# The 3x3 offset convolution of the first attention, computed on high and low parts in fp32r

### What is the reference?

```python
def _L1_conv_ref(x, Wq, Wk, Wv, off_w, off_b, attn_w, attn_b, Wo):   # x = layer norm of the image
    v = jnp.einsum('oc,nchw->nohw', Wv, x)
    offsets = _conv2d(x, off_w, off_b)                    # 3x3, 64 -> 144 channels
    aw = jax.nn.sigmoid(_conv2d(x, attn_w, attn_b))       # 3x3, 64 -> 72 channels
    ...
    sampled = corner(y0, x0, wy0 * wx0) + corner(y0, x1, wy0 * wx1) + corner(y1, x0, wy1 * wx0) + corner(y1, x1, wy1 * wx1)
    head_out = jnp.einsum('nhckxy,nhkxy->nhcxy', sampled, aw)
    return jnp.einsum('oc,nchw->nohw', Wo, head_out)
```

### What was edited?

`HaloParts` takes the place of `HaloSlots`. VectorE splits the normalised pixels into a high part (the low 12 bits of the float cleared) and the rest, both are turned together, and `xs` holds the high parts of a slot on partitions 0 to 63 and the low parts of the same slot on 64 to 127. ScalarE alone copies the 12 turned rows; VectorE and ScalarE each fill a part of the edges. The weights of each tap are turned onto both halves of the partitions, ScalarE reads them to SBUF, and VectorE splits them into `packed`: per tap 216 high columns and 216 low ones. Each slot is nine fp32r matmuls of 432 moving columns, and VectorE adds the bias to one half and then the other half to it, slot by slot. V still uses fp32 and 64 columns. The buffers of the layer norm's squares, the pixel parts and the unsplit weights now lie in `offsets`.

```diff
@@ @@
+class HaloParts:
+    PIECE = BX
+    READY = 3
+    def __init__(self, st, xn, ident, parts=None):
+        self.xn, self.ident = xn, ident
+        self.parts = parts or [st.sb(f"halo_parts{n}", [P, BX, 2, C]) for n in range(2)]
+        self.xs = st.sb("halo_slots", [P, HI, HJ, P])
+        self.ps = [st.ps(f"halo_turn{n}", [P, 2 * BANK]) for n in range(2)]
+        self.zeroed, self.high, self.split, self.turned = (st.sem(f"halo_{n}") for n in ("zeroed", "high", "split", "turned"))
+        self.copied = [st.sem(f"halo_copied{n}") for n in range(2)]
+        self.rows = st.sem("halo_rows")
+        self.ready = st.sem("halo_ready")
+    def pool(self, pool):
+        for edge in (self.xs[:, 0], self.xs[:, HI - 1], self.xs[:, 1:HI - 1, 0], self.xs[:, 1:HI - 1, HJ - 1]):
+            pool.memset(edge, 0.0).then_inc(self.zeroed, 1)
+    def tensor(self, pe):
+        for i in range(BY):
+            pe.wait_ge(self.split, i + 1)
+            if i >= 2:
+                pe.wait_ge(self.copied[i % 2], i // 2)
+            for j in range(BX):
+                mm = pe.transpose(self.ps[i % 2][:, j * P:(j + 1) * P], self.parts[i % 2][:, j].rearrange("p q c -> p (q c)"), self.ident[:])
+            mm.then_inc(self.turned, 1)
+    def _own_row(self, eng, copy, i):
+        eng.wait_ge(self.turned, i + 1)
+        flat = self.xs[:, i + 1, 1:1 + BX].rearrange("p j n -> p (j n)")
+        copy(flat.bitcast(F32R), self.ps[i % 2][:, 0:BX * P]).then_inc(self.copied[i % 2], 1)
+    def _edge_row(self, copy, dst, src, to, of):
+        v = self.xs[:, :, 1:1 + BX].rearrange("p i j (b Y X) -> p i j b Y X", b=B, Y=NY)
+        for b in range(B):
+            last = copy(v[:, dst, :, b, to].rearrange("p j Y X -> p j (Y X)").bitcast(F32R), v[:, src, :, b, of].rearrange("p j Y X -> p j (Y X)"))
+        return last
+    def _edge_col(self, copy, dst, src, to, of):
+        v = self.xs[:].rearrange("p i j (b X) -> p i j b X", X=NX)
+        return copy(v[:, :, dst, :, to].bitcast(F32R), v[:, :, src, :, of])
+    def scalar(self, act):
+        copy = lambda out, in_: act.activation(out, in_, ACT.Copy)
+        act.wait_ge(self.zeroed, 4)
+        for i in range(BY):
+            self._own_row(act, copy, i)
+        for copied in self.copied:
+            act.wait_ge(copied, BY // 2)
+        self._edge_row(copy, 0, HI - 2, slice(1, NY), slice(0, NY - 1)).then_inc(self.rows, 1)
+        act.wait_ge(self.rows, 2)
+        self._edge_col(copy, 0, HJ - 2, slice(1, NX), slice(0, NX - 1)).then_inc(self.ready, 1)
+    def vector(self, dve, ln=None):
+        for i in range(BY):
+            if ln:
+                dve.wait_ge(ln.ready, ln.slots_ready((i + 1) * BX))
+            if i >= 2:
+                dve.wait_ge(self.turned, i - 1)
+            x, part = self.xn[:, i * BX:(i + 1) * BX], self.parts[i % 2]
+            high_part(dve, part[:, :, 0], x).then_inc(self.high, 1)
+            dve.wait_ge(self.high, i + 1)
+            dve.tensor_tensor(part[:, :, 1], x, part[:, :, 0], ALU.subtract).then_inc(self.split, 1)
+        copy = lambda out, in_: dve.tensor_copy(out, in_)
+        for copied in self.copied:
+            dve.wait_ge(copied, BY // 2)
+        self._edge_row(copy, HI - 1, 1, slice(0, NY - 1), slice(1, NY)).then_inc(self.rows, 1)
+        dve.wait_ge(self.rows, 2)
+        self._edge_col(copy, HJ - 1, 1, slice(0, NX - 1), slice(1, NX)).then_inc(self.ready, 1)
+        dve.sem_inc(self.ready, 1)
+    def taps(self, i, j, slots=1):
+        return [self.xs[:, i + y, j + x:j + x + slots, :].rearrange("p j n -> p (j n)") for y in range(3) for x in range(3)]
...
-            ln = LayerNorm(st, X, xn, 1e-6)
-            halo = HaloSlots(st, xn, ident)
+            spare, taken = off[:].rearrange("p s o -> p (s o)"), 0
+
+            def lend(*dims):
+                nonlocal taken
+                flat = spare[:, taken:taken + int(np.prod(dims))]
+                taken += int(np.prod(dims))
+                names = "abcd"[:len(dims)]
+                return flat.rearrange(f"p ({' '.join(names)}) -> p {' '.join(names)}", **dict(zip(names, dims)))
+
+            ln = LayerNorm(st, X, xn, 1e-6, lend(2, LNP, C))
+            halo = HaloParts(st, xn, ident, [lend(BX, 2, C) for n in range(2)])
+            whole, mask = lend(9, NOFF), lend(9, NOFF)
             v = st.sb("v", [P, S, C])
-            off_w = st.sb("off_w", [HK, 2, C * 9])
-            att_w = st.sb("att_w", [HK, C * 9])
+            off_w, att_w = lend(2, C * 9)[0:HK], lend(C * 9)[0:HK]
             wv = st.sb("wv", [C, C])
-            pair_w = st.sb("pair_w", [P, 3, NOFF])
+            packed = st.sb("packed", [P, 9, 2, NOFF])
             wv_t = st.sb("wv_t", [P, C])
-            last_w = st.sb("last_w", [P, 3, NOFF])
...
-                for y in range(3):
-                    for x in range(3):
-                        rows = slice(C, P) if x == 1 else slice(0, C)
-                        col = NOFF if x == 2 else 0
-                        tap = slice(y * 3 + x, C * 9, 9)
+                for k in range(9):
+                    tap = slice(k, C * 9, 9)
+                    for rows in (slice(0, C), slice(C, P)):
                         for n, w in enumerate((off_w[:, 0, tap], off_w[:, 1, tap], att_w[:, tap])):
-                            mm = pe.matmul(ps_o[y][rows, col + n * HK:col + (n + 1) * HK], w, ident[0:HK, 0:HK], start=True, stop=True)
-                pe.matmul(ps_b[C:P, NOFF:NOFF + C], wv[:], ident[0:C, 0:C], start=True, stop=True)
-                pe.matmul(ps_b[0:C, NOFF:NOFF + C], wo[:], ident[0:C, 0:C], start=True, stop=True)
+                            pe.matmul(w_banks[k // 2][rows, (k % 2 * 3 + n) * HK:(k % 2 * 3 + n + 1) * HK], w, ident[0:HK, 0:HK], start=True, stop=True)
+                for rows in (slice(0, C), slice(C, P)):
+                    pe.matmul(ps_b[rows, NOFF:NOFF + C], wv[:], ident[0:C, 0:C], start=True, stop=True)
+                pe.matmul(ps_b[0:C, NOFF + C:NOFF + 2 * C], wo[:], ident[0:C, 0:C], start=True, stop=True)
                 pe.matmul(ps_b[:, 0:NOFF], ones[0:1, :], bias_row[:], start=True, stop=True).then_inc(s["w_turned"], 1)
-                halo.tensor(pe, ln)
-                pe.wait_ge(halo.ready, HaloSlots.READY)
-                pe.wait_ge(s["w_ready"], 3)
+                pe.wait_ge(s["w_read"], 1)
+                halo.tensor(pe)
+                pe.wait_ge(halo.ready, HaloParts.READY)
+                pe.wait_ge(s["w_ready"], 2)
+                pe.wait_ge(s["w_split"], 3)
                 for n in range(S):
                     i, j = divmod(n, BX)
                     m, k = divmod(n, CH)
-                    if n % 2 == 0 and n >= 6:
-                        pe.wait_ge(s["off"], n // 2 - 2)
+                    if n >= 3:
+                        pe.wait_ge(s["off"], n - 2)
                     taps = halo.taps(i, j)
-                    bank = ps_o[n // 2 % 3][:, n % 2 * NOFF:(n % 2 + 1) * NOFF]
-                    for y in range(3):
-                        pe.matmul(bank, taps[y][0], pair_w[:, y], start=(y == 0), stop=False)
-                    for y in range(3):
-                        mm = pe.matmul(bank, taps[y][1], last_w[:, y], start=False, stop=(y == 2))
-                    if n % 2:
-                        mm.then_inc(s["conv"], 1)
+                    for k9, rows in enumerate(taps):
+                        mm = pe.matmul(ps_o[n % 3][:, 0:2 * NOFF], rows.bitcast(F32R), packed[:, k9].rearrange("p a o -> p (a o)").bitcast(F32R),
+                                       start=(k9 == 0), stop=(k9 == 8))
+                    mm.then_inc(s["conv"], 1)
                     if k == 0 and m >= 2:
                         pe.wait_ge(s["v"], m - 1)
-                    mm = pe.matmul(halo.ps[m % 2][:, k * C:(k + 1) * C], taps[1][0], wv_t[:], start=True, stop=True)
+                    mm = pe.matmul(halo.ps[m % 2][:, k * C:(k + 1) * C], taps[4], wv_t[:], start=True, stop=True)
                     if k == CH - 1:
                         mm.then_inc(s["v_made"], 1)
...
-                act.wait_ge(s["w_zero"], 3)
-                for y in range(3):
-                    act.activation(pair_w[:, y], ps_o[y][:, 0:NOFF], ACT.Copy)
-                    last = act.activation(last_w[0:C, y], ps_o[y][0:C, NOFF:2 * NOFF], ACT.Copy)
-                last.then_inc(s["w_ready"], 1)
-                act.activation(wv_t[C:P], ps_b[C:P, NOFF:NOFF + C], ACT.Copy).then_inc(s["w_ready"], 1)
-                act.activation(wo_t[:], ps_b[0:C, NOFF:NOFF + C], ACT.Copy)
+                for n in range(5):
+                    m = min(2, 9 - 2 * n)
+                    last = act.activation(whole[:, 2 * n:2 * n + m].rearrange("p k o -> p (k o)"), w_banks[n][:, 0:m * NOFF], ACT.Copy)
+                last.then_inc(s["w_read"], 1)
+                act.activation(wv_t[:], ps_b[:, NOFF:NOFF + C], ACT.Copy)
+                act.activation(wo_t[:], ps_b[0:C, NOFF + C:NOFF + 2 * C], ACT.Copy).then_inc(s["w_ready"], 1)
```

(32 more changed lines are left out.)

### What did one profiled run look like?

One profiled execution on the slowest core, in us unless ns is written; L12 is line 12 of the kernel. 1 busy time (PEld: TensorE's weight loads), 2 busy tenths in 40 slices (PEclk: granted clock), 3 DMA queues, 4 the chain that ended last, 5 costly groups with the idle time before them and its releaser, 6 DMA issues. The chain is left out here.

```text
span 3816.3 us, 35587 instructions
## 1 busy us (share of the span) xinstructions
PE 2486.0 (65%) x13568; PEld 1899.2 (50%) x13568; DVE 2332.5 (61%) x2895; ACT 809.5 (21%) x1347; POOL 1685.5 (44%) x1499
## 2 busy tenths in 40 slices
PE   2868996980667889925577777786922555455541
PEld 2757995980333579912254545555312444344441
DVE  5992887120799678843466666664054666666656
ACT  1341553002233145500011111112100111111110
POOL 2000002000788511127677777751037777777730
PEclk7986998995889989957688888887955555555555
DMA  1000000005000011123233343331013333333321
GB/s 28 1 1 10 1 1 11 1 9 63 9 0 0 1 37 34 42 73 105 86 99 108 108 117 111 110 93 28 1 58 101 103 102 102 102 102 102 101 54 25
DMA packets 129052, 213.77 MB, mean 56 GB/s; under 512 B 47102, under 2 KB 83350, under 8 KB 128135
## 3 DMA queue, kind: packets, MB, share of 16 engines
q0 software_dynamic: 62208, 169.95, 15.3%
q1 hardware_dynamic: 66695, 41.81, 5.1%
HBM read 184.97 MB, written 26.69 MB: 55 GB/s over the span
## 5 line engine op out<-in xcount | busy, mean ns | idle before, releaser
L1918 POOL DMA_INDIRECT l3g_rows<-l_table,l_index x648 | 627.8, 969 | 196.9 <-issue 195.9
L1918 POOL DMA_INDIRECT l2f_rows<-l_table,l_index x648 | 617.9, 954 | 197.2 <-issue 189.6
L1968 PE MATMUL l2f_ps_sampled<-l2f_rows,ident 128*128 128x512 f32 (+1 forms) x1152 | 417.5, 523 | 179.0 <-DVEq L1980 146.1
L1648 POOL TENSOR_TENSOR l1w_point<-l1w_hat_x,l1w_hat_a 128x1296 f32<-128x1296 f32 x100 | 291.5, 2951 | 350.8 <-ACT l1w_hat_x L1609 234.2
L1968 PEld LDWEIGHTS l2f_ps_sampled<-l2f_rows,ident 128*128 128x128 f32 x1152 | 214.5, 222 | 385.9 <-issue 199.3
L1693 PE MATMUL l1w_ps_acc<-l1w_part,ident 128*128 128x384 f32 x600 | 236.5, 542 | 200.2 <-DVE l1w_part L1668 200.2
L1936 DVE TENSOR_TENSOR l2f_rows<-l2f_rows,l2f_ps_near_weight 128x2304 f32<-128x2304 f32 x72 | 183.8, 2553 | 268.4 <-DMA l2f_rows<-l_table,l_index 266.8
L1942 DVE TENSOR_REDUCE l3g_sampled<-l3g_rows 128x576 f32<-128x2304 f32 x72 | 293.3, 4073 | 2.5
L1693 PEld LDWEIGHTS l1w_ps_acc<-l1w_part,ident 128*128 128x128 f32 x600 | 118.0, 208 | 318.5 <-DVE l1w_part L1668 223.5
L2215 PE MATMUL l3g_ps_turn<-ident,l3g_sampled 128*128 128x128 f32 (+1 forms) x360 | 95.2, 430 | 214.2 <-DVE l3g_sampled L1942 214.2
L2223 PE MATMUL l3g_ps_out<-l_taps_w,l3g_sampled_t 128*128 128x64 f32 (+1 forms) x720 | 186.2, 431 | 61.3 <-ACT l3g_sampled_t L2261 61.3
(11 more groups left out here) (533 smaller groups left out, 5161.3 us busy)
## 6 DMA issues: line engine op xcount, KB each, us to landing
l2f_rows<-l_table,l_index POOLq DMA_INDIRECT x648
l3g_rows<-l_table,l_index POOLq DMA_INDIRECT x648
l_table<-l2x_xp SPq DMA_DIRECT2D x24, 320.0 KB
l_table<-late_xn SPq DMA_DIRECT2D x24, 320.0 KB
l1w_v_halo<-v_image SPq DMA_DIRECT2D x16, 320.0 KB
l_table<-l1f_next_zeros SPq DMA_DIRECT2D x4, 648.0 KB
load_x_channels<-in_x SPq DMA_DIRECT2D x4, 576.0 KB
v_image<-l1a_v SPq DMA_DIRECT2D x16, 144.0 KB
```

The costliest lines, as they stand in the source:

```text
L1648: pool.tensor_tensor(point[n % 2][:], hat_x[e][:], hat_a[(q * N + d) % 2][:], ALU.mult).then_inc(s["point"], 1)
L1918: pool.indirect_dma_start(out=self.rows[s % NBUF][:, k], out_offset=None, in_=self.table, in_offset=bass.IndirectOffsetOnAxis(ap=self.inde ...
L1968: mm = pe.matmul(out, self.ident[:], self.gather.rows[n][:, points, q * C:(q + 1) * C], start=(q == 0), stop=(q == CORNERS - 1))
```

### How long did it take before?

| what | us |
|---|---|
| median of the runs | 3813.66 |
| the profiled execution: its time / its span | 3818.27 / 3816.3 |
| first matmul of the offset convolution, its last one | 672.1, 847.1 |
| start of stage l1a (first instruction of VectorE), of its layer norm's last product | 617.34, 648.94 |
| VectorE's bias sum of two slots, 128x432, x36 | 21.9 in all, 0.607 each |
| VectorE's wait for the convolution, x36 | 157.6 |
| loading the pixels as fp32 weights (line 1525), mean of one | 0.193 |
| first sampling sum of stage l1w | 970.3 |

### What was predicted before the run?

TensorE was taken to bound the kernel in the convolution: 32 us less there, 5 us more preparation, so 27 us less, 3787 us, between 3777 and 3799; faster by over 0.2% 0.93, within 0.2% 0.03, slower 0.04.

### What happened to the run time?

The edit saved 0.74% of the run time.

The changed kernel takes 3784.72 us (median of four runs, 3783.45 to 3788.6) against 3813.11 us before (median of four, 3809.26 to 3818.27): ratio 0.9926, 95% interval 0.9909 to 0.9944, 28.4 us less. The spans of the two profiled executions lie further apart, 3816.3 and 3781.4 us, since the profiled run of before was the longest of its runs; the attention's stage already starts 2.8 us earlier in the profile after (614.54 against 617.34 us), ahead of everything that was changed. In all the profiles of this document that start lies between 614.54 and 621.45 us. So what follows counts from the start of the stage.

What follows compares the result with a forecast made beforehand.

Steps and rivals of the forecast that it cites:

- the price of a moving column in fp32r: Convolution: nine fp32r matmuls of 432 columns at 0.197 us replace six fp32 ones; slot 2.42 to 1.97 us, 32 us less.
- The convolution counts in full for the end: TensorE never pauses in the convolution and V's store and reload follow the last slot, so every microsecond counts in full.
- The feared case: Convolution: fp32r pixel loads, 0.19 us each, not hidden behind columns; slot 3.7 us, whole about 3910 us; slower given 0.04.
- VectorE's two sums: Convolution: two sums of 216 columns take about 0.9 us together, under the slot's 1.97, and stay hidden.
- The preparation: From the layer norm's end to the first convolution matmul, 22 us before; with all its changes it grows by 5 us.
- ScalarE's squares later, behind twice the weight turns: Preparation: doubled weight turns hold up ScalarE's squares by about 3 us.
- VectorE's split of the weights: Preparation: VectorE splits 1944 weight columns in three passes, some 5.5 to 6 us, before the first pixels are turned.
- pixel rows turned and copied, behind the layer norm or the split: Preparation: pixel splitting, some 0.9 us a row, runs at about the pace of the turns.
- edges of the halo: Preparation: cheaper edges, 128 partitions at a time on two engines, give 2 to 3 us back.

### Why was the prediction right, and where one of its terms was off?

**The cause of the gain is the price of a moving column in fp32r, and it was forecast right.** Splitting pixels and weights in high and low parts makes TensorE stream 3888 columns a slot in place of 1296, but at 0.48 ns each in place of 1.7 (the time from a slot's first matmul to V's, over its columns). The slot fell from 2.42 us to 1.99, where 1.97 was forecast from the kernel's own fp32r matmuls of 288 and 512 columns; within a slot the starts of the matmuls of 432 columns stand 0.197 us apart, the forecast figure. The convolution fell from 176.0 us to 144.0: 32 us less, as forecast, but 1.6 of them are luck. In the profiled execution of before the first slot ran at a granted clock of 0.59 and took 3.99 us, and in that of the changed kernel every slot ran at 1.00; the slots themselves make 30.7 us. With the same nine wide matmuls in plain fp32, and nothing else changed, a slot took 6.75 us and the kernel 4129.06 us, 344 us more than the changed one.

**The convolution counts in full for the end.** This was argued from VectorE's waits and from V's store and reload, which start behind the last slot, and it held within 3.3 us. Three kernels differ from the changed one only in this loop: plain fp32 matmuls, the halves added up in PSUM by matmuls of 216 columns, and the high weight columns alone. Their time from the first matmul to the reduction moved by +342.8, +19.0 and -53.4 us, and the kernels' time by +344.3, +18.7 and -50.1. The start of the stage, ahead of every change, lies up to 6.9 us apart in these profiles, so a rest of 3.3 us says nothing.

**Loads of the pixels stay hidden.** The feared case, 0.19 us of load on top of each matmul, did not come: a matmul of 432 columns and its load took 0.197 us together. The length of a load's record is not its price: with matmuls of 216 columns the pairs stood 0.112 us apart. But a pair is not free either. With the two halves as separate matmuls of 216 columns added up in PSUM, each cost these 0.112 us, so that two of them took 0.027 us more than one of 432, and the kernel took 3803.47 us. So of the 28.4 us, 9.6 to 11.3 (3813.11 or 3814.79, the medians of before beside the two sets of runs, less 3803.47) are there without the wide matmuls, and the other 18.7 or so come from the wide matmul, in which one load of the pixels serves both halves, and which VectorE's second sum pays for. Whether it is the load that is saved or a fixed part of every matmul, no run separates. The Trainium skill, in "TensorE: Matmul & The Clock Gate", section "LDWEIGHTS (loading the stationary operand)", gives a load's time as its columns over 1.2, in nanoseconds; the estimate for 128 columns by that page is 107 ns. The trace agrees in kind: matmuls of 216 columns, each with a load of 128, stood 0.107 to 0.114 us apart, most of them 0.112; that the load sets this distance is not shown.

**VectorE's two sums are hidden.** The forecast put them at 0.9 us a slot; they took 0.8 us from the first's start to the second's end, and VectorE waited 1.19 us more for each slot.

**The preparation was the term that was mis-sized: +5 us forecast, +1.4 measured.** The forecast's own parts add up to 5.5 to 7 us, of which it took 5. The kernels that share the new preparation took 56.2 to 56.5 us for it, against 54.8 in the one profile of before. The parts, by the two profiles:

| part of the preparation | forecast, us | measured, us |
|---|---|---|
| ScalarE's squares later, behind twice the weight turns | +3 | stage's start to the layer norm's end: 32.96 to 33.24, +0.3 |
| VectorE's split of the weights | +5.5 to 6 | 653.08 - 647.70 = 5.4 |
| pixel rows turned and copied, behind the layer norm or the split | 0 | 667.34 - 650.30 = 17.0 to 668.15 - 653.08 = 15.1, -2.0 |
| edges of the halo | -2 to -3 | 672.14 - 667.34 = 4.8 to 670.71 - 668.15 = 2.6, -2.2 |

The split and the edges came as forecast. The squares' delay was counted as if it lay on the path. The delay itself came, 2.7 us: the squares start 16.2 us behind the stage's start, against 13.5 before. But before the change VectorE came to them late, without a wait, since one of its first layer-norm instructions took 5.81 us beside GpSimd's clearing of the halo. With that clearing put back to its former size in the changed kernel, the instruction took 5.75 us again, VectorE's wait for the squares fell from 2.73 to 0.43 us, and the preparation took 56.5 us against 56.2: the delay fits into time in which VectorE was late anyway, up to these 0.43 us. The rest is the turning of the rows, which got 2.0 us shorter in spite of the splitting of each row; the two traces show it, and no experiment separated it. In the kernel's time the miss of 3.6 us hardly shows, 28.4 us less where 27 were forecast. The two profiles have 29.7 less, the 27 and the 3.6 without 0.9 us in the unchanged part behind the convolution; the 1.3 us between 29.7 and 28.4 are less than executions of one kernel differ by (3783.45 to 3788.6 us).

### What carries over to other kernels?

Price a moving column from rows of the same kernel before counting passes: three times the columns at 0.48 ns beat the fp32 ones at 1.7. When the stationary operand changes with every matmul, put all the columns that it must meet into one wide matmul, and let an idle VectorE add the halves: here that was 17 to 19 of the 28.4 us. When two engines prepare in parallel, a delay of one counts only by how far it passes the other's.

### What did the runs show of the hardware that was not expected?

- Matmuls of 216 fp32r columns with a full load of 128 columns each took 0.112 us, against 0.106 by the line through 288 and 512 columns, and 0.197 for 432, on that line. The first one of a slot, behind V's small fp32 matmul, took more: 0.184 us with 216 columns and 0.280 with 432. With that delay V cost 0.22 us a slot.
- A tensor_scalar of VectorE on 128 x 18 elements took 5.81 us before, 3.28 after and 5.75 with the clearing put back, and elsewhere in the same traces 0.18 us. Each time it ended within 0.1 us of GpSimd's clearing of the halo (624.54 and 624.45, 619.20 and 619.13, 628.59 and 628.56 us), while the tensor_reduce beside the start of the clearing kept its 1.35 us. The Trainium skill, in "GPSIMD Engine Reference", section "Specifications", says that GpSimd shares its SBUF interfaces with VectorE, with contention for VectorE instructions in a two-port mode or with two SBUF inputs; the trace agrees that GpSimd's work holds VectorE, by these three pairs of times; in which mode the instruction ran, no trace shows.
- The first slots ran at full clock in some executions and not in others. In the kernel with the clearing put back, the first two slots took 3.68 and 2.70 us against 1.99, at a granted clock of 0.56 in the stretch from 677 to 684 us, close to the lower level of 1.2 GHz, after a preparation at 0.59; the convolution took 2.4 us more for it. With the preparation at 0.61 the changed kernel and the one in plain fp32 had a clock of 1.00 from the first slot, while the one with the halves added up in PSUM lost 1.6 us in its first two slots (0.76 from 672 to 679 us), and the one with the high weight columns alone as much in its second and third (0.79 from 673 to 681 us). Before the change the preparation ran at 0.62, and the first slot lost 1.6 us. What decided between them was not found.
